# A two-layer graph network on eight cores: biases of the last layer written into PSUM by ScalarE, and the last stage taken block by block

## Chip, cores and metric

One Trainium2 chip, eight cores that run the same program on different data and never talk to each other. The metric is the device time in microseconds (us) of the slowest core, as the median of several executions. Each core has TensorE (PE; its weight loads are shown as PEld), VectorE (DVE), ScalarE (ACT), GpSimd (POOL) and the queue engine SyncE (SP). The trace holds one execution.

## What is computed

Sixteen graphs of 512 nodes with 384 features, two per core, go through two graph layers. The first is made of two attention steps (layers 0 and 1 of its weights); the second is the one that the change touches. Its reference, cut to what matters:

```python
u = einsum('bld,bmd->blm', h, h) / sqrt(d)
delta = softmax(u) * adjacency
attn = delta / (sum(delta, axis=2) + 1e-10)
h_left  = h @ W_left.T  + b_left
h_self  = h @ W_self.T  + b_self
h_right = h @ W_right.T + b_right
attn_left  = where(j > i, attn, 0);  attn_right = where(j < i, attn, 0)
ctx = attn_left @ h_left + diag(attn)[..., None] * h_self + attn_right @ h_right
o = (ctx - mu) / sqrt(var + 1e-12) * gamma + beta
x = x + relu(o)          # mu, var over the features of a row
```

All of it is in fp32; h is a normalised and clamped x.

## The kernel before

**Stages.** Work is cut into six stages s: 0 to 3 are the first layer (two attention steps on each of the two graphs), 4 and 5 are the second layer on graph 0 and graph 1. Rows of a graph are four blocks b of 128 nodes, features three chunks k of 128. Each engine has one instruction list, written out by hand, and the engines meet through semaphores.

**Precision.** Every fp32 operand is split into a high part (written by ACT) and the rest, the low part (written by DVE or POOL). A product is three matmuls: high by high, high by low, low by high (`mm3`, lines 718 to 721).

**Names.** `t` are the transposed features of a stage (PE transposes `xhat`, ACT writes `ht_hi`, DVE `ht_lo`); `hl`, `hr` and `hs` are the left, right and own values, nine matmuls for a block; `c` is the context, ctx with a row sum beside it, fifteen matmuls for a block in stages 4 and 5. All of them are written into four PSUM banks, `ring`, that go round in the order of `ring_jobs`: a job may start when the job four places earlier has been read. Scores lie in four further banks (`score`), the attention weights in `td`, `d_hi` and `d_lo`.

**Bias.** In stages 4 and 5 the three biases are added by PE: before the nine matmuls of a block stands a tenth, `add_bias` (line 793), which multiplies a constant block by `bias_rows` and opens the sum.

**Left values.** In stage 4 PE waits for all features, high and low, and then makes `hl` block by block. In stage 5 `values_outer` (lines 808 to 828) writes the four biases first, each when its bank is free, and then goes chunk by chunk over all four blocks, with the transposes of the attention weights of stage 4 (`turn`, line 992) between the chunks.

**The end.** PE makes the four contexts of stage 4 with the `turn`s of stage 5 between them, then `hr` for four blocks, `hs` for four blocks, and the four contexts of stage 5 (lines 1037 to 1047). DVE, in step with the contexts of stage 4, makes the weights of stage 5 (`weight_of`) and takes each context row block: adds the own value, forms sums and moments (`soft_row`, lines 1213 to 1235). Afterwards come the low parts of `hr`, the scale of graph 0 (`soft_scale`) and `centre` (line 1167) of its four blocks. The last stretch on DVE is set by a string, `TURNS`, which weaves eight generators: `affine` of graph 0 (`n`), the rows of graph 1's blocks (`0` to `3`), and others. The rest of the final rows is shared out: ACT clamps graph 0's rows (line 706), POOL adds them to x (line 427), and for blocks 0 and 1 of graph 1 ACT and POOL do scale, shift, clamp and part of the additions (lines 435, 437, 578, 713). SP sends graph 0 in one transfer and graph 1 in four.

Of the kernel before, what the change touches and what calls it, by code (L numbers as in the profile page):

```python
# [24 lines left out]
ALU = mybir.AluOpType  # L25
ACT = mybir.ActivationFunctionType
# [16 lines left out]


TURNS = "nnnn00000000101010111112121212c2223232323c2323333r333"

V_LIN, V_LN_A, V_LN_B, V_LEFT, V_RIGHT, V_SELF, V_GAMMA, V_BETA = 0, 2, 3, 4, 5, 6, 7, 8
# [6 lines left out]
def ring_jobs():  # L54
# [25 lines left out]
    add("hr", 5, range(NB))  # L80
    add("hs", 5, range(NB))
    add("c", 5, range(NB))
# [4 lines left out]
JOB_AT = {n: job for job, n in JOBS.items()}  # L87

# [12 lines left out]
SHARED = {2: [2, 3], 3: [3], 5: [0, 1]}  # L101
# [7 lines left out]
def gnn_kernel(nc, x_in, adj_in, adjt_in, w_in, vec_in, lnab_in, out):  # L109
    with ExitStack() as ctx:  # L110
# [94 lines left out]
        value_biased = sem("value_biased")  # L205
        values_copied = sem("values_copied")
# [10 lines left out]
        normed = sem("normed")  # L217
# [3 lines left out]
        out_ready_pool = sem("out_ready_pool")  # L221
# [20 lines left out]
        clamped = sem("clamped")  # L242
# [72 lines left out]
        def _(sp):  # L315
# [47 lines left out]
            for n, b in enumerate((0, 2, 1, 3)):  # L363

                if n == 0:
                    sp.wait_ge(out_ready_pool, 1)
                else:
                    sp.wait_ge(out_ready[1], n)
                sp.dma_start(out[1, b * P:(b + 1) * P, :], xres[1][:, b, :]).then_inc(out_done, 16)
# [4 lines left out]
        def _(pool):  # L374
# [48 lines left out]
            def add_rows(q, b):  # L423

                x = q % 2
                pool.wait_ge(clamped, count(q - 4, b))
                pool.tensor_tensor(xres[x][:, b, :], rows_of[q][:, b, :], xres[x][:, b, :],
                                   ALU.add).then_inc(out_ready_pool if x else out_ready[0], 1)

            def scale_and_shift(q, b):  # L430

                gain, bias = (V_LN_A, V_LN_B) if q < 4 else (V_GAMMA, V_BETA)
                block = rows_of[q][:, b, :]
                pool.wait_ge(normed_act, shared_number(q, b))
                pool.tensor_tensor(block, block, vec[:, gain, :], ALU.mult).then_inc(scaled, 1)
                pool.wait_ge(scaled, shared_number(q, b))
                pool.tensor_tensor(block, block, vec[:, bias, :], ALU.add).then_inc(shifted, 1)
# [48 lines left out]
            for b in range(NB):  # L486
                add_rows(4, b)
            scale_and_shift(5, 0)
            add_rows(5, 0)
            scale_and_shift(5, 1)  # L490


        @block.scalar
        def _(act):
# [22 lines left out]
            def values_hi(s, name, hi, ks=range(NB)):  # L517
                for k in ks:
# [4 lines left out]
                    else:  # L523
                        act.wait_ge(ring_full, job(name, s, k))
                        act.activation(hi[:, k, 0:H], bank(name, s, k)[:, 0:H], ACT.Copy).then_inc(value_hi, 1)

# [149 lines left out]
            context_rows(3)  # L676
            upper_scores(4, 0)
            upper_scores(4, 1)
            shared_norms(3)
            for k in range(NB):  # L680
                copy_values(k)
                values_hi(4, "hr", hr_hi[0], [k])
            self_values(4, [0, 1])
            pre_norm(5, xhat)
            self_values(4, [2])
            for k in range(NC):
                feature_hi(5, k)
# [20 lines left out]
            for b in SHARED[5]:  # L708
                act.wait_ge(context_scaled, 4 + b + 1)
                context_norm(5, b).then_inc(normed_act, 1)  # L710
                if b == 0:
                    act.wait_ge(shifted, shared_number(5, b))
                    act.activation(rows_of[5][:, b, :], rows_of[5][:, b, :], ACT.Relu).then_inc(clamped, 1)
# [3 lines left out]
        def _(pe):  # L717
            def mm3(dst, a, b, start, stop):
                pe.matmul(dst, a[0], b[0], start=start, stop=False)  # L719
                pe.matmul(dst, a[0], b[1], start=False, stop=False)  # L720
# [855 lines left out]
```

## Time and profile before

| what | value |
|---|---|
| median of 3 executions | 267.07 us (267.02 to 267.36) |
| profiled execution | 266.86 us, of which the span from first to last instruction on the slowest core is 265.3 us |
| PE busy | 248.6 us of the span |
| DVE, ACT, POOL busy | 168.2, 110.0 and 122.2 us |
| last PE instruction starts | before 253.0 us |
| DVE starts its last instruction | 262.50 us |

Busy time is an average over stages with different limits. All eight cores lie between 264.4 and 265.3 us. The 1.6 us between span and time lie outside the instructions. In a line of the timeline the first number is the start from the beginning of the span, the second the duration; where several instructions are merged the duration is that of all, and in brackets stands idle time of the engine before it with what ended it. Consecutive matmuls overlap, so the distance of their starts, not their duration, is what one more of them costs.

### The profile page before, as it was taken

What the parts mean: (1) busy time and instruction counts of PE and PEld (TensorE: products, weight loads), DVE (VectorE), ACT (ScalarE), POOL (GpSimd) and SP (SyncE); (2) the same over time, 40 slices, a digit from 0 to 9 for tenths busy, and PEclk for the clock granted to TensorE, in tenths of its full rate; (3) what the DMA queues carried; (4) which work ended last, traced back from release to release, by engine and by line L of the source; (5) the groups of instructions that cost most, each with busy time, mean ns of one, the idle gap of its engine ahead of it and who ended that gap; (6) DMA issues with size and microseconds to landing.
All of it is one profiled execution on the core that took longest, in us unless ns stands there. A gap on an engine that the chain in (4) does not pass through costs nothing.

```text
span 265.3 us, 4903 instructions; the slowest of 8 cores (264.4 to 265.3 us)
## 1 busy us (share of the span) xinstructions
PE 248.6 (94%) x1438; PEld 235.8 (89%) x1438; DVE 168.2 (63%) x508; ACT 110.0 (41%) x201; POOL 122.2 (46%) x136
## 2 busy tenths in 40 slices
PE   5999999999999999999999999999999999999910
PEld 5998899899999899998998998999998999999900
DVE  1654765254756324668458988838948658765895
ACT  2453325733374522474624118722545644324110
POOL 2179016852089600095610718993339544403460
PEclk9999999999999999999999999999999999999995
DMA  5997008833000200000030000000000000000302
GB/s 127 255 316 274 1 4 217 278 91 90 0 2 0 89 2 1 0 4 0 0 91 1 0 0 2 1 0 2 0 2 4 0 2 0 1 2 0 119 31 89
DMA packets 4729, 13.94 MB, mean 53 GB/s; under 512 B 608, under 2 KB 2656, under 8 KB 4448
## 3 DMA queue, kind: packets, MB, share of 16 engines
q1 hardware_dynamic: 4272, 13.05, 16.3%
q10 hardware_dynamic: 432, 0.59, 0.9%
q8 instruction: 12, 0.20, 0.3%
q14 instruction: 13, 0.11, 0.1%
HBM read 12.06 MB, written 1.57 MB: 51 GB/s over the span
## 4 chain that ended last, share of the span: by engine, by line
PE 89%; DVE 5%; issue 4%; POOL 1%; ACT 0%; DVEq 0%; POOLq 0%; ACTq 0%
PE ring L719 15%; PE ring L721 15%; PE ring L720 15%; PE score L720 6%; PE score L719 6%; PE score L721 6%; PE score L998 3%; PE ring L776 3%; PE ring L775 3%; PE ring L779 3%; PE ring L903 2%; PE ring L793 2%; PE score L992 1%; DVE ht_lo L1294 1%; PE ring L838 1%
## 5 line engine op out<-in xcount | busy, mean ns | idle before, releaser
L412 POOL TENSOR_TENSOR td<-td,adjt 128x512 f32<-128x512 f32 x13 | 16.6, 1299 | 60.8 <-ACT td L539 60.8
L406 POOL TENSOR_TENSOR d_lo<-td,d_hi 128x512 fp32r<-128x512 f32 (+1 forms) x22 | 30.3, 1393 | 14.9 <-ACT d_hi L568 14.9
L721 PE MATMUL ring<-w_hi,ht_lo 128*128 128x384 f32 x96 | 32.4, 337 | 0.0
L719 PE MATMUL ring<-w_hi,ht_hi 128*128 128x384 f32 x96 | 32.3, 337 | 0.0
L720 PE MATMUL ring<-w_lo,ht_hi 128*128 128x384 f32 x96 | 32.2, 335 | 0.0
L1310 DVE TENSOR_TENSOR mix<-ring,mix 128x512 fp32r<-128x512 f32 x24 | 15.8, 687 | 23.6 <-ACT mix L515 23.6
L719 PE MATMUL score<-mix,ht_hi 128*128 128x384 f32 (+1 forms) x96 | 29.9, 311 | 0.0
L721 PE MATMUL score<-mix,ht_lo 128*128 128x384 f32 (+1 forms) x96 | 29.6, 308 | 0.0
L720 PE MATMUL score<-mix,ht_hi 128*128 128x384 f32 (+1 forms) x96 | 29.6, 308 | 0.0
L719 PE MATMUL ring<-hl_hi,d_hi 128*128 128x386 f32 x84 | 28.7, 342 | 0.0
L721 PE MATMUL ring<-hl_hi,d_lo 128*128 128x386 f32 x84 | 28.5, 340 | 0.0
L720 PE MATMUL ring<-hl_lo,d_hi 128*128 128x386 f32 x84 | 28.5, 339 | 0.0
L393 POOL TENSOR_TENSOR w_lo<-w_stage,w_hi 128x384 fp32r<-128x384 f32 x21 | 21.3, 1045 | 5.7 <-ACT w_hi L501 5.7
L568 ACT ACTIVATE d_hi<-td 128x512 fp32r<-128x512 f32 (+1 forms) x24 | 15.7, 667 | 17.1 <-POOL td L412 9.0
L515 ACT ACTIVATE mix<-ring 128x512 fp32r<-128x512 f32 x24 | 13.5, 599 | 20.3 <-PE ring L721 14.9
L574 ACT ACTIVATE xhat<-ring,small 128x384 f32<-128x384 f32 x16 | 9.3, 582 | 23.4 <-DVE small L1145 23.4
L719 PEld LDWEIGHTS score<-mix,ht_hi 128*128 128x128 f32 x96 | 18.1, 188 | 0.3
L720 PEld LDWEIGHTS score<-mix,ht_hi 128*128 128x128 f32 x96 | 18.0, 188 | 0.1
L721 PEld LDWEIGHTS ring<-w_hi,ht_lo 128*128 128x128 f32 x96 | 18.0, 188 | 0.0
L720 PEld LDWEIGHTS ring<-w_lo,ht_hi 128*128 128x128 f32 x96 | 18.0, 188 | 0.0
L719 PEld LDWEIGHTS ring<-w_hi,ht_hi 128*128 128x128 f32 x96 | 18.0, 188 | 0.0
L721 PEld LDWEIGHTS score<-mix,ht_lo 128*128 128x128 f32 x96 | 18.0, 188 | 0.0
(185 smaller groups left out, 629.2 us busy)
## 6 DMA issues: line engine op xcount, KB each, us to landing
w_stage<-in_w SPq DMA_DIRECT2D x7, 576.0 KB, 4.7
adjt<-in_adjt SPq DMA_DIRECT2D x2, 1024.0 KB, 10.3
adjn<-in_adj SPq DMA_DIRECT2D x2, 640.0 KB, 12.0
vec<-in_vec SPq DMA_DIRECT2D x1, 960.0 KB, 13.2
xres<-in_x SPq DMA_DIRECT2D x2, 384.0 KB, 9.2
out<-xres SPq DMA_DIRECT2D x1, 768.0 KB, 3.7
out<-xres SPq DMA_DIRECT2D x4, 192.0 KB, 1.9
adjt<-in_w SPq DMA_DIRECT2D x1, 576.0 KB, 10.8
```

What stands on the lines that cost most here:

```text
L393: pool.tensor_tensor(w_lo[:, n % 3, k, :], stage_of(n)[:, k, :], w_hi[:, n % 3, k, :].bitcast(F32), ALU.subtract).then_inc(w_lo_done, 1)
L406: pool.tensor_tensor(d_lo[:, J, 0:w], td[:, J, 0:w], d_hi[:, J, 0:w].bitcast(F32), ALU.subtract).then_inc(weight_lo, 1)
L412: pool.tensor_tensor(td[:, J, 0:S], td[:, J, 0:S], adjt[s % 2][:, J, :], ALU.mult).then_inc(weight_done, 1)
L515: act.activation(hi[:, k, :], bank(name, s, k)[:, :], ACT.Copy).then_inc(mixed_hi, 1)
L568: act.activation(d_hi[:, J, 0:w], td[:, J, 0:w], ACT.Copy).then_inc(weight_hi, 1)
L574: act.activation(rows_of[q][:, b, :], bank("c", q, b)[:, 0:H], ACT.Copy, scale=rden[:, b:b + 1]).then_inc(context_read, 1)
L719: pe.matmul(dst, a[0], b[0], start=start, stop=False)
L720: pe.matmul(dst, a[0], b[1], start=False, stop=False)
L721: return pe.matmul(dst, a[1], b[0], start=False, stop=stop)
L775: pe.matmul(bank(name, s, c)[:, :], w[0], high, start=k == 0, stop=False)
L776: pe.matmul(bank(name, s, c)[:, :], w[1], high, start=False, stop=False)
L1310: dve.tensor_tensor(lo[:, k, :], bank(name, s, k)[:, :], hi[:, k, :].bitcast(F32), ALU.subtract).then_inc(mixed_lo, 1)
```

## The change

Five edits:

- `hr` and `hs` of stages 4 and 5 lose their bias matmul. ACT copies the bias row (`vec`) into the bank ahead of time (`seed`), and the nine matmuls add onto it. `hl` keeps its bias matmul.
- Block 0 of `hl` does its six matmuls with high features first: in stage 4 in a function of its own, `values_high_first`; in stage 5 inside `values_outer`, between the first and the second bias.
- The last stage goes block by block on PE: `hr`, `hs` and context of block 0, then of block 1, and so on. The term with the block's own right values comes last in its context, and alone waits for their low part.
- DVE makes `centre` of graph 0's blocks 0 to 2 inside the loop of stage 4's contexts. Only the low part of block 0 of `hr` is made ahead of the last stretch, those of blocks 1 to 3 inside it, at the steps `LOW_STEPS`.
- ACT and POOL have no part in the final rows any more. DVE does the affine and the addition of all eight row blocks; those of graph 0, eight instructions, are woven into the work on block 0 of graph 1 (`first_graph_rows`).

```diff
-    add("hr", 5, range(NB))
-    add("hs", 5, range(NB))
-    add("c", 5, range(NB))
+    for b in range(NB):
+        for name in ("hr", "hs", "c"):
+            add(name, 5, [b])
...
+            def seed(name, s, k):
+                what, q, c = JOB_AT[JOBS[name, s, k] - 4]
...
+                bias = V_RIGHT if name == "hr" else V_SELF
+                act.activation(bank(name, s, k)[:, 0:H], vec[:, bias, :], ACT.Copy).then_inc(seeded, 1)
...
             for J in range(NB):
                 weight_hi_of(5, J)
-            values_hi(5, "hr", hr_hi[1])
-            self_values(5)
+                if J > 1:
+                    seed(("hr", "hs")[J - 2], 5, 0)
             for b in range(NB):
-                act.wait_ge(normed, b + 1)
-                act.activation(rows_of[4][:, b, :], rows_of[4][:, b, :], ACT.Relu).then_inc(clamped, 1)
...
+                values_hi(5, "hr", hr_hi[1], [b])
+                if b < NB - 1:
+                    seed("hr", 5, b + 1)
+                self_values(5, [b])
+                if b < NB - 1:
+                    seed("hs", 5, b + 1)
...
-            values(4, "hl", 0)
+            values_high_first(4, "hl", 0, 0)
+            values(4, "hl", 0, range(1, NB))
...
-            values(5, "hr", 1)
-            values(5, "hs", 2)
-            context(5)
+            for b in range(NB):
+                values(5, "hr", 1, [b])
+                values(5, "hs", 2, [b])
+                context(5, [b])
...
             for b in range(NB):
                 weight_of(5, b)
+                if b > 0:
+                    dve.wait_ge(dve_chain, moments_done[b - 1])
+                    centre(4, b - 1)
                 finish(soft_row(4, b))
-            values_lo(5, "hr", hr_lo[1], hr_hi[1])
+            values_lo(5, "hr", hr_lo[1], hr_hi[1], [0])
...
-            for turn in TURNS:
-                next(turns[turn], None)
+            first_rows = first_graph_rows()
+            for b in range(NB):
+                for step, _ in enumerate(soft_block(b)):
+
+                    next(first_rows, None)
+                    if b < NB - 1 and step == LOW_STEPS[b]:
+                        values_lo(5, "hr", hr_lo[1], hr_hi[1], [b + 1])
```

The order of instructions at three places. On PE, the start of stage 5's left values. Before, the four bias matmuls (L793) stand ahead of all others; L819 and L820 use high features, L825 low ones:

```order
L793 MATMUL ring<-bias_rows,minus_r 128x384 [waits w_lo_done,ht_lo_done]
L793 MATMUL ring<-bias_rows,minus_r 128x384 [waits ht_lo_done] x2
L793 MATMUL ring<-bias_rows,minus_r 128x384 [waits self_copied]
L819 MATMUL ring<-w_hi,ht_hi 128x384 [waits ht_hi_done]
L820 MATMUL ring<-w_lo,ht_hi 128x384
```

And now, at the same place:

```order
L795 MATMUL ring<-bias_rows,minus_r 128x384 [waits w_lo_done,ht_lo_done]
L831 MATMUL ring<-w_hi,ht_hi 128x384 [waits ht_hi_done]
L832 MATMUL ring<-w_lo,ht_hi 128x384
L831 MATMUL ring<-w_hi,ht_hi 128x384 [waits ht_hi_done]
L832 MATMUL ring<-w_lo,ht_hi 128x384
L831 MATMUL ring<-w_hi,ht_hi 128x384 [waits ht_hi_done]
L832 MATMUL ring<-w_lo,ht_hi 128x384
L795 MATMUL ring<-bias_rows,minus_r 128x384 [waits ht_lo_done] x2
L795 MATMUL ring<-bias_rows,minus_r 128x384 [waits self_copied]
```

Six matmuls of block 0 moved ahead of the second bias.

On ACT, the end of the program. Before, the four high parts of stage 5's weights (`d_hi`), then the four right values (`ht_hi`), the four own values (`adjn`), and the final rows:

```order
L568 ACTIVATE d_hi<-td 128x640 [waits weight_done,ring_full] x4
L525 ACTIVATE ht_hi<-ring 128x384 [waits ring_full] x4
L590 ACTIVATE adjn<-ring 128x384 [waits ring_full] x4
L706 ACTIVATE xhat<-xhat 128x384 [waits normed] x4
L578 ACTIVATE adjt<-adjt,small 128x384 [waits context_scaled]
```

And now; a row with `ring<-vec` is a seed:

```order
L568 ACTIVATE d_hi<-td 128x640 [waits weight_done,ring_full] x3
L525 ACTIVATE ring<-vec 128x384 [waits soft_read]
L568 ACTIVATE d_hi<-td 128x640 [waits weight_done,ring_full]
L525 ACTIVATE ring<-vec 128x384 [waits soft_read]
L509 ACTIVATE ht_hi<-ring 128x384 [waits ring_full]
L525 ACTIVATE ring<-vec 128x384 [waits soft_read]
L590 ACTIVATE adjn<-ring 128x384 [waits ring_full]
L525 ACTIVATE ring<-vec 128x384 [waits value_lo_dve]
```

The seed of the first `hs` block now stands behind the fourth `d_hi`, which waits for DVE's last weights.

On DVE, block 0 of graph 1, after the change. L1206 and L1212 on `xhat` are graph 0's affine and addition, L1338 is the low part of the next `hr` block, and the rows on `small` are the chain of an inverse square root:

```order
L1201 SCALAR_TENSOR_TENSOR adjt<-adjt,moments,vec 128x384
L1123 TENSOR_SCALAR small<-small 128x1 [waits dve_chain]
L1124 TENSOR_SCALAR small<-small 128x1
L1206 SCALAR_TENSOR_TENSOR xhat<-xhat,small,vec 128x384
L1338 TENSOR_TENSOR ht_lo<-ring,ht_hi 128x384 [waits value_hi]
L1127 TENSOR_SCALAR small<-small 128x1 [waits dve_chain]
L1212 SCALAR_TENSOR_TENSOR xres<-xhat,xres 128x384 [waits dve_chain]
L1128 SCALAR_TENSOR_TENSOR small<-small 128x1 [waits dve_chain]
L1212 SCALAR_TENSOR_TENSOR xres<-xhat,xres 128x384 [waits dve_chain]
```

Before, the four affines stood ahead of the first row of graph 1 and the four additions were POOL's.

## Rows read from the trace of the kernel before

**Rows 1.** The page: busy us, share of the span and instructions of each engine.

```profile
PE 248.6 (94%) x1438; PEld 235.8 (89%) x1438; DVE 168.2 (63%) x508; ACT 110.0 (41%) x201; POOL 122.2 (46%) x136
```

**Rows 2.** Stretches: length, busy time per engine (instructions), granted clock, DMA share, GB/s.

```profile
228.20:242.20 14.00, 14.00 (x81) 14.00 (x81) 9.52 (x31) 4.18 (x8) 1.85 (x2) 1.00 0.01 2
242.20:253.00 10.80, 10.57 (x61) 10.26 (x59) 7.63 (x31) 2.85 (x6) 5.56 (x6) 1.00 0.20 73
253.00:265.30 12.30, 0.00 (x0) 0.00 (x0) 9.22 (x34) 1.23 (x2) 3.65 (x4) 0.68 0.18 65
```

**Rows 3.** Chain that ended last: last matmul of context 0, first DVE step.

```profile
244.69 0.19 PE ring L721
244.97 0.61 DVE adjt L1221
```

**Rows 4.** Timeline: stage 4's left values and the low parts that context 3 needs.

```profile
162.27 0.41 PE L793 MATMUL ring<-bias_rows,minus_r 128*128 128x384 f32 x1 [0.63 <-DVE ht_lo L1294]
163.96 5.00 POOL L400 TENSOR_TENSOR hl_lo<-pt,hl_hi 128x384 fp32r<-128x384 f32 x4
```

**Rows 5.** Timeline: normalised rows, transposes and high features of stage 5.

```profile
195.04 1.25 DVE L1125 TENSOR_SCALAR xhat<-xres,moments,small 128x384 f32<-128x384 f32 x3
196.47 1.47 PE L903 MATMUL ring<-ident,xhat 128*128 128x128 f32 x12
198.11 1.58 ACT L508 ACTIVATE ht_hi<-ring 128x512 fp32r<-128x512 f32 x3 [0.89 <-PE ring L903]
```

**Rows 6.** Timeline of PE: biases of stage 5's left values, the matmul behind them.

```profile
199.65 0.41 PE L793 MATMUL ring<-bias_rows,minus_r 128*128 128x384 f32 x1
...
200.84 0.59 PE L793 MATMUL ring<-bias_rows,minus_r 128*128 128x384 f32 x2 [0.19 <-DVE ht_lo L1294]
201.27 0.38 PE L819 MATMUL ring<-w_hi,ht_hi 128*128 128x384 f32 x1
```

**Rows 7.** Timeline: stage 5's weights on DVE, first low part on POOL, last high on ACT.

```profile
219.03 0.69 DVE L1379 TENSOR_TENSOR td<-score,adjt 128x512 f32<-128x512 f32 x1 [0.77 <-PE score L992]
221.24 1.56 POOL L406 TENSOR_TENSOR d_lo<-td,d_hi 128x640 fp32r<-128x640 f32 x1 [5.20 <-ACT d_hi L568]
221.91 0.69 DVE L1379 TENSOR_TENSOR td<-score,adjt 128x512 f32<-128x512 f32 x1 [0.31 <-DVE moments L1107]
228.02 0.69 DVE L1379 TENSOR_TENSOR td<-score,adjt 128x512 f32<-128x512 f32 x1 [0.66 <-DVE moments L1107]
229.27 0.74 ACT L568 ACTIVATE d_hi<-td 128x640 fp32r<-128x640 f32 x1 [2.49 <-DVE unread L1382]
```

**Rows 8.** Timeline of DVE: first low part, graph 0's scale and affines, graph 1's chains.

```profile
230.76 0.56 DVE L1317 TENSOR_TENSOR ht_lo<-ring,ht_hi 128x384 fp32r<-128x384 f32 x1 [0.17 <-DVE moments L1107]
...
236.37 0.15 DVE L1208 SCALAR_TENSOR_TENSOR small<-small 128x4 f32<-128x4 f32 x1
...
240.53 2.21 DVE L1172 SCALAR_TENSOR_TENSOR xhat<-xhat,small,vec 128x384 f32<-128x384 f32 x4 [0.18 <-DVE small L1084]
...
246.65 0.66 DVE L1242 SCALAR_TENSOR_TENSOR small<-moments,small 128x1 f32<-128x1 f32 x1
...
248.31 0.16 DVE L1095 SCALAR_TENSOR_TENSOR small<-small 128x1 f32<-128x1 f32 x1
...
260.45 0.16 DVE L1095 SCALAR_TENSOR_TENSOR small<-small 128x1 f32<-128x1 f32 x1
...
262.50 0.56 DVE L1178 SCALAR_TENSOR_TENSOR xres<-adjt,xres 128x384 f32<-128x384 f32 x1
```

**Rows 9.** Timeline of ACT: its cheapest and dearest row of this shape nearby.

```profile
242.70 1.75 ACT L706 ACTIVATE xhat<-xhat 128x384 f32<-128x384 f32 x4
250.38 0.71 ACT L578 ACTIVATE adjt<-adjt,small 128x384 f32<-128x384 f32 x1 [5.92 <-DVE small L1256]
```

**Rows 10.** Timeline: a small DVE step and the POOL instruction beside it.

```profile
251.23 1.01 POOL L435 TENSOR_TENSOR adjt<-adjt,vec 128x384 f32<-128x384 f32 x1 [3.94 <-ACT adjt L578]
251.38 0.86 DVE L1095 SCALAR_TENSOR_TENSOR small<-small 128x1 f32<-128x1 f32 x1
```

More of the change, by code:

```diff
@@ L87 @@
 JOB_AT = {n: job for job, n in JOBS.items()}
+SEEDS = ([("hr", 4, k) for k in range(NB)] + [("hs", 4, k) for k in range(NB)] +
+         [("hr", 5, 0), ("hs", 5, 0), ("hr", 5, 1), ("hs", 5, 1), ("hr", 5, 2), ("hs", 5, 2), ("hr", 5, 3), ("hs", 5, 3)])
 def value_number(s, name, k):
@@ L525, in values_hi @@
                         act.activation(hi[:, k, 0:H], bank(name, s, k)[:, 0:H], ACT.Copy).then_inc(value_hi, 1)
+            def seed(name, s, k):
+                what, q, c = JOB_AT[JOBS[name, s, k] - 4]
+                if what == "c" and q < 4:
+                    act.wait_ge(context_read, count(q, c))
+                elif what == "c":
+                    act.wait_ge(soft_read, count(q - 4, c))
+                elif (what, q) == ("hr", 4):
+                    act.wait_ge(value_hi, value_number(q, what, c) + 1)
+                elif what == "hr":
+                    act.wait_ge(*value_low(q, what, c))
+                else:
+                    act.wait_ge(self_copied, count(q - 4, c))
+                bias = V_RIGHT if name == "hr" else V_SELF
+                act.activation(bank(name, s, k)[:, 0:H], vec[:, bias, :], ACT.Copy).then_inc(seeded, 1)
             def copy_values(k):
@@ L676, in _ @@
             context_rows(3)
+            for k in range(NB):
+                seed("hr", 4, k)
             upper_scores(4, 0)
@@ L682, in _ @@
                 values_hi(4, "hr", hr_hi[0], [k])
+                if k < NB - 1:
+                    seed("hs", 4, k)
             self_values(4, [0, 1])
@@ L685, in _ @@
             self_values(4, [2])
+            seed("hs", 4, NB - 1)
             for k in range(NC):
@@ L799, in values, with values_high_first, first_block_high @@
                 for b in bs:
-                    wait_bank(name, s, b)
-                    if s >= 4:
-                        add_bias(s, name, slot, b)
+                    if name in ("hr", "hs"):
+                        pe.wait_ge(seeded, SEEDS.index((name, s, b)) + 1)
+                    else:
+                        wait_bank(name, s, b)
+                        if s >= 4:
+                            add_bias(s, name, slot, b)
                     for k in range(NC):
                         m = mm3(bank(name, s, b)[:, 0:H], feat(s, k, b * P, (b + 1) * P), weight(slot, k),
-                                k == 0 and s < 4, k == NC - 1)
+                                k == 0 and s < 4, k == NC - 1, name in ("hr", "hs"))
                     m.then_inc(ring_full, 1)
+            def values_high_first(s, name, slot, b):
+                wait_weight(s, slot)
+                pe.wait_ge(bias_ready, 1)
+                wait_bank(name, s, b)
+                add_bias(s, name, slot, b)
+                first_block_high(s, name, slot, b, range(NC))
+                for k in range(NC):
+                    wait_feat(s, k)
+                    m = pe.matmul(bank(name, s, b)[:, 0:H], feat(s, k, b * P, (b + 1) * P)[1], weight(slot, k)[0],
+                                  start=False, stop=k == NC - 1)
+                m.then_inc(ring_full, 1)
+            def first_block_high(s, name, slot, b, ks):
+                for k in ks:
+                    wait_feat_hi(s, k)
+                    high = feat(s, k, b * P, (b + 1) * P)[0]
+                    pe.matmul(bank(name, s, b)[:, 0:H], high, weight(slot, k)[0], start=False, stop=False)
+                    pe.matmul(bank(name, s, b)[:, 0:H], high, weight(slot, k)[1], start=False, stop=False)
             def values_outer(s, name, slot, ks, parts=(0, 1)):
@@ L814, in values_outer @@
                         add_bias(s, name, slot, b)
+                        if b == 0:
+                            first_block_high(s, name, slot, 0, range(NC))
                 for k in ks:
-                    wait_feat_hi(s, k)
-                    for b in range(NB if 0 in parts else 0):
+                    for b in range(1, NB if 0 in parts else 1):
                         high = feat(s, k, b * P, (b + 1) * P)[0]
```

99 lines of the change are left out of this document (35 added, 64 removed).

## The prediction

> **What bounds the kernel now.** I read the page first, then the stretches, then the chain that ended last. By the page PE is the bound: it works 94% of the span [rows 1]. The stretches say that this holds only up to 253.0 us: in the 12.3 us behind it PE runs nothing and DVE is busy 9.22 us [rows 2]. The chain leaves PE earlier still: it goes over to DVE at 244.97, as soon as context 0 of stage 5 is there (last matmul at 244.69), and stays on DVE [rows 3] up to the addition that starts at 262.50 and takes 0.56 [rows 8], so 263.06. The remaining 2.2 us of the 265.3 us span are the last transfer. So two things set the time: when DVE can begin on context 0, and how long its list of 18.1 us is from there on. When PE ends is of no account by itself. Ahead of the end, PE counts where its own work and not a wait is the limit; three waits lie near the change [rows 4 to 6].
>
> **The change part by part.** I count in the clock of the trace before.
>
> *Biases.* Of 24 bias matmuls 16 go, for four `hr` and four `hs` blocks in each of stages 4 and 5. The stretch 228.2 to 242.2 is `hr` and `hs` of stage 5, 80 matmuls with eight biases in 14.0 us [rows 2], so one more matmul is 0.175 us. Seven biases ahead of stage 5's transposes are 1.23 us of PE, the eight at the end 1.40.
>
> *Left values of stage 4.* The 0.63 us in which PE waited for DVE's low features [rows 4] is filled by matmuls on high features. But 40 matmuls on, at 162.27 + 7.0 = 169.3, context 3 starts, and it needs low parts that POOL ends at 163.96 + 5.00 = 168.96 [rows 4]. So 0.3 us come through, with 0 and 0.8 as ends; I take the POOL row.
>
> *Transposes of stage 5.* PE comes there 1.23 + 0.3 earlier, at 194.9 instead of 196.47 [rows 5]. It then waits: the last normalised block is done at 195.04 + 1.25 = 196.29, or 196.0 with the 0.3 above, and only then can the last three of the twelve transposes go. Before, the twelve ended at 197.94 and ACT began 0.17 later, at 198.11. Three transposes behind 196.1 end near 196.7, so ACT begins at 196.85: 1.25 us earlier. Ends: 0.3, if ACT is still at its seeds then, and 1.5, if nothing waits.
>
> *Left values of stage 5.* Four biases took from 199.65 to 201.27, 1.62 us for 0.70 us of work, since each waited for DVE's low features [rows 6]. Six high matmuls, 1.05 us, now stand behind the first bias. By then the second and third bank are free, so the rest follows closely: first bias 0.25, then 9 x 0.175, makes 1.83 us instead of 1.62, with 1.05 us less to do afterwards. Gain 0.85; ends 0 and 0.92, the idle time there was. PE's waits with a releaser behind 155 us are those of rows 4 and 6 alone, and ACT, DVE and POOL between here and the contexts of stage 4 work on what PE hands them, so all of it moves: 1.25 + 0.85 = 2.1 us earlier. I count on in the old clock and take the 2.1 off at the end.
>
> *Seeds.* No row writes PSUM from ACT. The nearest rows of the shape are 0.44 us (four in 1.75) and 0.71 us [rows 9]; I take 0.45, because a seed is a plain copy as the first is nearly. Sixteen are 7.2 us on an engine that is busy 4.18 of 14.0 us [rows 2], and cost nothing except where one stands behind something late. That is the seed of the first `hs` of stage 5, behind the fourth `d_hi`. That `d_hi` started 1.25 us after DVE's last weights (229.27 against 228.02 [rows 7]).
>
> *`centre` inside the loop.* Such a step holds the next one back by 0.53 us (four in 2.21, the last 0.61 [rows 8]). Weights 0 to weights 1 took 2.88 us, from 219.03 to 221.91 [rows 7]; the next two rounds now take 3.41. The last weights start at 219.03 + 2.88 + 6.82 = 228.73 instead of 228.02. The old loop has 0.35 us more idle time ahead of the last weights than ahead of the second (0.66 against 0.31); if that comes back, it is 229.08. So `d_hi` is at 229.98, the seed 0.66 behind it, done at 231.1. PE has ended `hr` block 0 (228.2 + 9 x 0.175) at 229.8 and waits 1.4 us: all that the eight biases gave back. Then `hs` takes 1.6 and the context, at 0.178 for each of 15 matmuls, 2.67 (60 in the 10.6 busy us of the next stretch [rows 2]); DVE, 0.28 behind the last start [rows 3], can take context 0 at 235.6 instead of 244.97.
>
> *DVE up to there.* The first low part of `hr` started 230.76 - 228.02 = 2.74 us after the last weights; now a `centre` is between: 228.73 + 3.27 = 232.0. It takes 0.48 until the next start. The scale of graph 0 went from 236.37 to 240.53 [rows 8] with four `centre`s in it; three are gone, each worth 0.53 less the 0.2 of a dependent step's wait that it filled: 4.16 - 1.0 = 3.15. So DVE is free at 235.65, at the same time as context 0.
>
> *DVE behind it.* One block alone: from row sum to the step at 248.31 it took 3.34 us, of which 0.50 was one small step that lasted 0.66 instead of 0.16; `centre` in that chain adds 0.33, as it fills waits; from the same step of block 3 (260.45) to the end (263.06) 2.61, less 0.27 for an addition of another block inside: 2.84 + 0.33 + 2.34 = 5.5 us. A low part inside adds 0.2. Block 0 has graph 0's eight steps too, 4 x 0.53 + 4 x 0.47 = 4.0, of which 1.2 fall into waits: 8.5. Together 8.5 + 5.7 + 5.7 + 5.5 = 25.4, more than the 18.1 before, because ACT and POOL did part of it. End: 235.65 + 25.4 = 261.05, 2.0 us ahead of 263.06.
>
> *Does PE hold DVE up?* Context 1 needs its low part at 240.8, and DVE has it at 235.65 + 4.7 = 240.3. Context 2 needs it at 246.6, and DVE, behind through block 0, has it at 247.7: PE waits 1.1 us. Context 3 is ready at 254.6, DVE comes for it at 255.55. So PE has 1 us in hand.
>
> *Sum.* 2.0 + 2.1 = 4.1, less 0.2 for half of the loop's unexplained 0.35: 3.9 us. The profiled execution's 266.86 becomes 262.96. The median is 0.2 above that execution, so I put the median at **263.2 us**.
>
> **The rivals.**
>
> *PE sets the end (260.5).* If DVE is through block 0 quicker, each context waits only for PE: from context 0, 33 matmuls or 5.82 us a block, the last ready for DVE at 253.1, plus 5.5 makes 258.6, or 256.5 with the 2.1 off, 6.6 us ahead. For it speaks that a later block takes DVE 5.7, about what it takes PE; against it, that eight more steps stand in block 0 and nowhere else.
>
> *The gain ahead of the end is lost (265.0).* If seeds come late at stage 5's transposes, ACT's high features start only 0.3 us earlier, and the six high matmuls meet biases that wait no more. Then 2.0 - 0.2 + 0.3 = 2.1 us remain: 264.8 in the profiled execution. For it speaks that ACT gets three instructions for a block where it had two; against it, that a third of 0.45 us fits into the 1.6 us that PE takes for a block.
>
> *Slower (267.9): DVE held by POOL.* A small DVE step that started at 251.38 lasted 0.86 us, to 252.24, which is when the POOL instruction of 251.23 ended [rows 10]. The `centre`s now stand in the loop in which POOL makes `d_lo`. By my times they just miss it: POOL's first ran from 221.24 to 222.80, and the first `centre` comes about 1 us behind the weights of 221.91, at 222.9 [rows 7]; the others come later in their rounds. If all three meet it from its start, each is held by 1.56: 4.7 us later at 235.65, against the 3.9 won, or 0.8 us slower. It decides from 3.9 us of holding on. The Trainium skill has this as a rule (SBUF — State Buffer, "Who interferes with whom"): a DVE instruction with two SBUF inputs and a GpSimd instruction that reads SBUF exclude each other, and the second waits for the first to end. The trace agrees, with those 0.86 us. `centre` reads two SBUF operands, so by the rule it would be held if it met one.
>
> **How the numbers follow.** The forecast as worked out: 0.74. PE sets the end: 0.08. Gain ahead lost: 0.12. Slower: 0.04. No change, by parts of the last two: 0.02. The forecast's own range is 262.3 to 264.2: 0.35 for the loop, 0.4 for the transposes, 0.5 for DVE's list of 40 steps. The range for 8 in 10 reaches up to the lost gain and not down to PE's bound: 261.8 to 265.0. About 0.2% (0.5 us) is what a measurement of this kernel can tell from no change; faster by more 0.94, within 0.02, slower 0.04.
>
> **What would show each step.** ACT's first high features of stage 5 about 1.25 us earlier (196.85); DVE's first weights of stage 5 about 2.1 earlier (216.9); a wait of PE of about 1.4 us for the seed ahead of the first `hs` of stage 5, and one of about 1.1 us for DVE ahead of the last term of context 2; DVE without idle time from 233.6 to the end at about 259.1; POOL empty from about 230.5. The prediction is wrong if DVE waits for PE in the last stage, if `centre` lasts over 0.7 us, or if the high features start less than 0.6 us earlier.

## The result, and the profile after

| | before | after |
|---|---|---|
| median | 267.04 us (4 executions) | 264.02 us (4 executions, 263.90 to 264.19) |
| ratio, 95% interval | 1 | 0.9885 [0.9868, 0.9902] |
| profiled execution, span | 266.86, 265.3 us | 263.9, 262.2 us |
| DVE's last operation ends | 263.06 us | 259.98 us |

The change saves 3.0 us; 3.9 were forecast. On the page PE has its 16 matmuls less, DVE and ACT a little more work, POOL 9 us less [rows 1]:

```profile
PE 245.7 (94%) x1422; PEld 232.4 (89%) x1422; DVE 170.8 (65%) x515; ACT 112.8 (43%) x210; POOL 113.0 (43%) x127
```

The next rows answer to [rows 4]: the low parts on POOL, and PE's first matmul of context 3, in the timeline.

```profile
164.13 5.00 POOL L397 TENSOR_TENSOR hl_lo<-pt,hl_hi 128x384 fp32r<-128x384 f32 x4
169.49 0.41 PE L721 MATMUL ring<-hl_hi,d_hi 128*128 128x386 f32 x1 [0.74 <-POOL hl_lo L397]
```

PE's wait of 0.63 us ahead of the left values is gone, and a wait of 0.74 us for POOL stands 40 matmuls later. To [rows 5, 6] answer, in the timeline of stage 5, the normalised rows, the transposes, the high features, the biases, and at 208.22 the last weights of stage 4:

```profile
195.23 1.25 DVE L1159 TENSOR_SCALAR xhat<-xres,moments,small 128x384 f32<-128x384 f32 x3
195.96 1.55 PE L937 MATMUL ring<-ident,xhat 128*128 128x128 f32 x12 [0.46 <-DVE xhat L1159]
197.39 1.58 ACT L492 ACTIVATE ht_hi<-ring 128x512 fp32r<-128x512 f32 x3 [0.32 <-PE ring L937]
198.93 0.41 PE L795 MATMUL ring<-bias_rows,minus_r 128*128 128x384 f32 x1
200.22 0.69 PE L795 MATMUL ring<-bias_rows,minus_r 128*128 128x384 f32 x3
208.22 0.69 DVE L1400 TENSOR_TENSOR td<-score,adjt 128x512 f32<-128x512 f32 x1 [0.24 <-DVE unread L1403]
```

From the normalised rows to the high features it is 2.16 us instead of 3.07, and the three later biases stand together, with no wait between them. The loop and what follows it (to [rows 7, 8]): first and last weights of stage 5, a `centre` (L1201), the fourth `d_hi`, the seed of the first `hs` (L525), PE's first matmul on it, the first low part, and DVE's start on context 0.

```profile
217.44 0.69 DVE L1400 TENSOR_TENSOR td<-score,adjt 128x512 f32<-128x512 f32 x1 [0.77 <-PE score L1026]
227.15 0.69 DVE L1400 TENSOR_TENSOR td<-score,adjt 128x512 f32<-128x512 f32 x1 [0.31 <-DVE moments L1141]
228.16 0.62 DVE L1201 SCALAR_TENSOR_TENSOR xhat<-xhat,moments,vec 128x384 f32<-128x384 f32 x1
228.40 0.74 ACT L568 ACTIVATE d_hi<-td 128x640 fp32r<-128x640 f32 x1 [2.29 <-DVE unread L1403]
229.04 0.47 ACT L525 ACTIVATE ring<-vec 128x384 f32<-128x384 f32 x1
229.66 0.41 PE L721 MATMUL ring<-w_hi,ht_hi 128*128 128x384 f32 x1 [1.49 <-ACT ring L525]
230.43 0.56 DVE L1338 TENSOR_TENSOR ht_lo<-ring,ht_hi 128x384 fp32r<-128x384 f32 x1 [0.17 <-DVE moments L1141]
234.25 0.61 DVE L1255 SCALAR_TENSOR_TENSOR adjt<-adjn,small,ring 128x384 f32<-128x384 f32 x1 [0.38 <-PE ring L723]
```

Behind that DVE waits for no other engine. Its blocks begin at 234.25, 242.66, 248.75 and 254.48 and end at 259.98. In the rows below, L1255 starts a block, L1131 and L1206 are two dependent steps near its end that wait 0.18 us for the step before, and L1212 is a block's last addition. Seven such waits of 0.18 us stand bare, with no independent operation in them, in the four blocks (the first at 241.46, the last at 258.70); three are shown.

```profile
242.66 0.61 DVE L1255 SCALAR_TENSOR_TENSOR adjt<-adjn,small,ring 128x384 f32<-128x384 f32 x1
...
246.47 0.27 DVE L1131 TENSOR_SCALAR small<-small 128x1 f32<-128x1 f32 x1 [0.18 <-DVE small L1129]
...
247.19 0.62 DVE L1206 SCALAR_TENSOR_TENSOR adjt<-adjt,small,vec 128x384 f32<-128x384 f32 x1 [0.18 <-DVE small L1132]
248.28 0.56 DVE L1212 SCALAR_TENSOR_TENSOR xres<-adjt,xres 128x384 f32<-128x384 f32 x1 [0.47 <-DVE adjt L1206]
248.75 0.61 DVE L1255 SCALAR_TENSOR_TENSOR adjt<-adjn,small,ring 128x384 f32<-128x384 f32 x1
...
258.70 0.62 DVE L1206 SCALAR_TENSOR_TENSOR adjt<-adjt,small,vec 128x384 f32<-128x384 f32 x1 [0.18 <-DVE small L1132]
259.42 0.56 DVE L1212 SCALAR_TENSOR_TENSOR xres<-adjt,xres 128x384 f32<-128x384 f32 x1
```

The 0.47 ahead of 248.28 is odd: between the same two operations 0.10 us pass in the other blocks (258.70 + 0.62 to 259.42). PE's waits from 150 us on, by what ended them (total, times, longest):

```profile
PE ring L721 <- ACT ring L525: 1.5, 1, 1.5
PE ring L721 <- DVE ht_lo L1338: 1.2, 1, 1.2
PE ring L721 <- POOL hl_lo L397: 0.7, 1, 0.7
PE ring L937 <- DVE xhat L1159: 0.5, 1, 0.5
```

### The profile page after: what moved, and what is told of

The parts are those of the page before. It is cut to its first block, busy times and chain, and to the rows that moved or that the text cites. A ratio compares the mean times of both kernels' runs of the same rounds, so it can differ in the third digit from the quotient of the medians.

```text
span 262.2 us, 4905 instructions; the slowest of 8 cores (261.5 to 262.2 us)
## 1 busy us (share of the span) xinstructions
PE 245.7 (94%) x1422; PEld 232.4 (89%) x1422; DVE 170.8 (65%) x515; ACT 112.8 (43%) x210; POOL 113.0 (43%) x127
## 4 chain that ended last, share of the span: by engine, by line
PE 70%; DVE 12%; issue 9%; DMA 4%; POOL 2%; ACT 2%; DVEq 1%; SPq 0%; ACTq 0%; POOLq 0%
PE ring L721 12%; PE ring L723 11%; PE ring L722 11%; PE score L722 6%; PE score L723 6%; PE score L721 6%; PE ring L778 3%; PE ring L777 3%; PE ring L781 3%; PE ring L937 3%; DMA td<-in_w 2%; POOL hl_lo L397 2%; DVE stats L1136 2%; DMA xres<-in_x 1%; DVE adjt L1255 1%
## 5 line engine op out<-in xcount | busy, mean ns | idle before, releaser
L721 PE MATMUL ring<-w_hi,ht_hi 128*128 128x384 f32 x93 | 31.6, 339 | 1.5 <-ACT ring L525 1.5
L723 PE MATMUL ring<-w_hi,ht_lo 128*128 128x384 f32 x93 | 31.3, 337 | 0.0
L722 PE MATMUL ring<-w_lo,ht_hi 128*128 128x384 f32 x93 | 31.1, 335 | 0.0
L721 PEld LDWEIGHTS ring<-w_hi,ht_hi 128*128 128x128 f32 x93 | 17.4, 188 | 1.8 <-issue 1.8
L539 ACT ACTIVATE td<-td 128x512 f32<-128x512 f32 x16 | 9.8, 628 | 18.7 <-DVE td L1383 10.9
```

Source lines behind the costliest of these rows:

```text
L539: act.activation(td[:, J, 0:S], td[:, J, 0:S], ACT.Exp).then_inc(exp_done, 1)
L721: pe.matmul(dst, a[0], b[0], start=start, stop=False, skip_group_check=onto_seed)
L722: pe.matmul(dst, a[0], b[1], start=False, stop=False, skip_group_check=onto_seed)
L723: return pe.matmul(dst, a[1], b[0], start=False, stop=stop, skip_group_check=onto_seed)
```

## The experiments

All edits are to the changed kernel; ratios are to the kernel before on the same chip, where the changed kernel has 0.9885. One per cent is 2.67 us. The changed kernel's own ratio is uncertain too (0.9868 to 0.9902), so the times tell two kernels apart from some 0.6 us on, 0.8 us where an interval is wide; below that the traces decide.

**Stage 5's biases back on PE.** Its seeds are taken out and its eight bias matmuls come back.

```diff
-                if J > 1:
-                    seed(("hr", "hs")[J - 2], 5, 0)
...
-                if b < NB - 1:
-                    seed("hr", 5, b + 1)
...
-                    if name in ("hr", "hs"):
+                    if (name, s, b) in SEEDS:
                         pe.wait_ge(seeded, SEEDS.index((name, s, b)) + 1)
```

> The changed kernel (264.0 us) with the eight bias matmuls of stage 5's right and own values back on TensorE and stage 5's eight seeds gone; all else stays. Theory A (the end is set by VectorE's list from context 0 on, and by when that list begins): TensorE works 1.4 us more, but the wait of 1.5 us for the seed ahead of the first own-value block is gone, so context 0 comes about 1.4 us earlier than VectorE can take it; VectorE's 0.38 us wait ahead of its first row of graph 1 goes. 263.8 us, between 263.5 and 264.1. Theory B (matmuls saved at the end are the gain): 8 x 0.175 = 1.4 us slower, 265.4 us.

Measured: 265.36 us, 0.9879 [0.9864, 0.9894]. No loss: these eight matmuls cost nothing where they stood, since PE without them, in the changed kernel, waits 1.49 us for a seed.

**Stage 4's biases back on PE.** The same for the eight of stage 4.

```diff
-            for k in range(NB):
-                seed("hr", 4, k)
...
-                if k < NB - 1:
-                    seed("hs", 4, k)
...
-            seed("hs", 4, NB - 1)
```

> The changed kernel with the eight bias matmuls of stage 4's right and own values back on TensorE and stage 4's eight seeds gone. Theory A: seven of them lie ahead of stage 5's transposes; the high features of stage 5 started 0.72 us earlier in the trace (0.88 with the 0.16 us by which that execution ran late from the start), limited by VectorE's normalised rows, and that is what is lost: 264.9 us, between 264.7 and 265.1. Theory B: all eight count in full, 265.4 us. Theory C (this shift is lost before the end): 264.0 us.

Measured: 266.39 us, 0.9917 [0.9904, 0.9931], 0.85 us more than the changed kernel. Its timeline, normalised rows and high features:

```profile
196.94 1.25 DVE L1153 TENSOR_SCALAR xhat<-xres,moments,small 128x384 f32<-128x384 f32 x3
200.02 1.58 ACT L491 ACTIVATE ht_hi<-ring 128x512 fp32r<-128x512 f32 x3 [0.89 <-PE ring L931]
```

3.08 us apart, as in the kernel before. The biases were worth their time only here.

**Stage 5's left values in the old order.**

```diff
-                        if b == 0:
-                            first_block_high(s, name, slot, 0, range(NC))
                 for k in ks:
-                    for b in range(1, NB if 0 in parts else 1):
+                    wait_feat_hi(s, k)
+                    for b in range(NB if 0 in parts else 0):
```

> The changed kernel with stage 5's left values in the old order: four biases first, then chunk by chunk over four blocks. Theory A: the shift of the trace grew from 0.72 us at the high features of stage 5 to 1.59 us at stage 5's scores, so 0.87 us is lost: 264.9 us, between 264.6 and 265.1. Rival: what TensorE gains there it loses again in waits for the attention weights, 264.0 us.

Measured: 266.18 us, 0.9911 [0.9898, 0.9925], 0.7 us more. In its timeline the step from the high features to the last weights of stage 4 takes 11.67 us, against 208.22 - 197.39 = 10.83 in the changed kernel: 0.84.

```profile
199.11 1.58 ACT L492 ACTIVATE ht_hi<-ring 128x512 fp32r<-128x512 f32 x3 [0.31 <-PE ring L936]
210.78 0.69 DVE L1399 TENSOR_TENSOR td<-score,adjt 128x512 f32<-128x512 f32 x1 [0.24 <-DVE unread L1402]
```

**Stage 4's left values in the old order.**

```diff
-            values_high_first(4, "hl", 0, 0)
-            values(4, "hl", 0, range(1, NB))
+            for k in range(NC):
+                wait_feat(4, k)
+            values(4, "hl", 0)
```

> One part undone: the left values of stage 4 are multiplied as before, each block's high and low passes together once all features are there; all else is as in the changed kernel. Theory A, read from the trace of the changed kernel: this part is worth nothing, because the context product that follows waits for POOL's last low part of stage 3 either way (that low part ends at 169.13 us in the changed kernel, at 168.96 in the kernel before, and the product starts 0.36 to 0.39 us behind it); the time is that of the changed kernel, 0.9885 of the kernel before, within 0.1 us, and TensorE's wait of 0.74 us ahead of the third context goes back to the left values. Theory B, the step as predicted: 0.3 us more, a ratio of 0.9896.

Measured: 264.25 us, 0.9877 [0.9863, 0.9890]: nothing lost. B's 0.9896 lies outside by less than the changed kernel's ratio is uncertain, so the trace has to decide. In its timeline PE comes to context 3 without a wait, 0.42 us behind POOL's end at 169.55, where the changed kernel came 0.36 behind 169.13:

```profile
164.54 5.01 POOL L397 TENSOR_TENSOR hl_lo<-pt,hl_hi 128x384 fp32r<-128x384 f32 x4
169.97 0.39 PE L721 MATMUL ring<-hl_hi,d_hi 128*128 128x386 f32 x1
```

**The last stage in the old order on PE.** All right values, all own values, then the four contexts; biases on PE, the low parts of the right values all ahead of the blocks; otherwise DVE keeps its new list.

```diff
-            for b in range(NB):
-                values(5, "hr", 1, [b])
-                values(5, "hs", 2, [b])
-                context(5, [b])
+            values(5, "hr", 1)
+            values(5, "hs", 2)
+            context(5)
```

> The changed kernel with the last stage on TensorE in the old order (four right, four own, four contexts, with the eight biases on TensorE as in e1_bias5), the low parts of all four right values ahead of VectorE's scale as before, and VectorE's new list behind it. Theory A: VectorE gets context 0 at about 243.2 us (244.97 before, less the 1.76 us by which TensorE reaches the right values earlier) instead of 234.25, its list takes about 25.1 us from there, so 268.3 and with the last transfer 270.5 us of span: 272.2 us, between 271 and 273, slower than before the change. Theory B (the gain comes from fewer matmuls and from filled waits, the block order is of little account): 265 to 266 us.

Measured: 273.59 us, 1.0187 [1.0173, 1.0201], 8.1 us more than the changed kernel and slower than the kernel before. DVE, ready with its scale, waits for context 0:

```profile
245.11 0.61 DVE L1247 SCALAR_TENSOR_TENSOR adjt<-adjn,small,ring 128x384 f32<-128x384 f32 x1 [5.64 <-PE ring L716]
```

So PE's order by blocks pays for everything that DVE took over from ACT and POOL. Up to 1.4 us of the 8.1 can be the eight biases, which in this order all stand ahead of context 0 (8 x 0.175).

**First own seed ahead of the last upper half.**

```diff
-                if J > 1:
-                    seed(("hr", "hs")[J - 2], 5, 0)
+                if J == 2:
+                    seed("hr", 5, 0)
+                    seed("hs", 5, 0)
```

> The changed kernel with the seed of stage 5's first own-value block moved on ScalarE ahead of the fourth high part of the attention weights. Theory A: TensorE's wait of 1.5 us goes, context 0 comes 1.4 us earlier, but VectorE is free only at about 234.0 us instead of its start at 234.25: 263.8 us, between 263.5 and 264.0. Theory B (TensorE sets the end): 1.4 us faster, 262.6 us.

Measured: 265.47 us, 0.9871 [0.9846, 0.9896]: within the measurement no change. PE's wait of 1.49 us goes, but DVE's own scale is not done sooner (table below):

```profile
235.73 0.61 DVE L1256 SCALAR_TENSOR_TENSOR adjt<-adjn,small,ring 128x384 f32<-128x384 f32 x1 [0.32 <-PE ring L724]
```

The row puts the idle 0.32 us down to PE, but here PE's last matmul of context 0 starts at 233.60, 2.1 us ahead. With all four edits (below) the same 0.32 us are put down to DVE's own last step of the scale. So of the 0.38 us ahead of context 0 in the changed kernel, PE accounts for 0.06.

**The first graph's operations dealt out over blocks 0 to 2.** `first_rows` yields four scalings and four additions of 128x384; the changed kernel takes one at each of block 0's first eight steps. In this run row block 0 of the first graph is scaled with a value that block 0 of the second has begun to overwrite, so that part of the output is not the reference's.

```diff
-                    next(first_rows, None)
+                    if step in (4, 6, 8):
+                        next(first_rows, None)
```

> The changed kernel with the eight steps of graph 0's rows spread over blocks 0, 1 and 2 of graph 1 (three, three, two) instead of all in block 0. Theory A: VectorE's list stays as long, since each step fills one wait of about 0.15 us wherever it stands; TensorE's wait of 1.2 us for VectorE's low part in context 2 goes, with no effect on the end: 264.0 us, between 263.7 and 264.3. Theory B (TensorE's waits set the end): 1.2 us faster, 262.8 us.

Measured: 264.44 us, 0.9831 [0.9808, 0.9853]. My theory that a filler is worth the same anywhere fell. B's size was nearer, but not its reason: in the changed kernel DVE already waits for no other engine in these blocks. What changed is the number of bare waits, three instead of seven, and the list from context 0 to the end takes 24.74 us, as good as in the next run; that the two ratios differ is within their intervals.

**The same with the scale kept.** The steps are 2, 6 and 8 instead of 4, 6 and 8, so every block is scaled with its own value.

```diff
-                    next(first_rows, None)
+                    if step in (2, 6, 8):
+                        next(first_rows, None)
```

> The first graph's eight operations of 128x384 are dealt out over VectorE's blocks 0 to 2 of the last stage, at the third, seventh and ninth step of each, and no longer at the first eight steps of block 0; here each block of the first graph is scaled before its scale is overwritten, unlike in the earlier spread. Theory A, formed after that run: what counts is how many waits between dependent small operations stay bare. In the changed kernel seven of 0.18 us stand bare in the last stage, in the earlier spread three; so VectorE's list shortens by 4 x 0.18 = 0.7 us and the time falls by that, to a ratio of 0.9858. The idle 0.37 us of block 1 may go or stay on top: 0.9845 if it goes. Theory B, the one held before: each operation fills one wait wherever it stands, no change, 0.9885.

Measured: 263.56 us, 0.9854 [0.9841, 0.9867], 0.8 us less than the changed kernel; A is right. Its timeline has the start of block 0, the three bare waits, and the last addition:

```profile
235.36 0.61 DVE L1255 SCALAR_TENSOR_TENSOR adjt<-adjn,small,ring 128x384 f32<-128x384 f32 x1 [0.37 <-PE ring L723]
...
253.43 0.62 DVE L1206 SCALAR_TENSOR_TENSOR adjt<-adjt,small,vec 128x384 f32<-128x384 f32 x1 [0.18 <-DVE small L1132]
...
258.12 0.27 DVE L1131 TENSOR_SCALAR small<-small 128x1 f32<-128x1 f32 x1 [0.18 <-DVE small L1129]
...
258.84 0.62 DVE L1206 SCALAR_TENSOR_TENSOR adjt<-adjt,small,vec 128x384 f32<-128x384 f32 x1 [0.18 <-DVE small L1132]
259.56 0.56 DVE L1212 SCALAR_TENSOR_TENSOR xres<-adjt,xres 128x384 f32<-128x384 f32 x1
```

From 235.36 to 260.12 are 24.76 us, against 25.73 in the changed kernel: four waits of 0.18, and the odd idle time, which shows nowhere here; together they would be 1.08 us, and 0.97 came.

**No wait for the moments ahead of the next weights.** In the loop the row's last wait (0.31 us ahead of each of three weights) is left to the `centre` that needs it.

```diff
-                finish(soft_row(4, b))
+                row = soft_row(4, b)
+                for _ in range(3):
+                    next(row)
+                if b == NB - 1:
+                    finish(row)
```

> The changed kernel without one wait on VectorE: in the loop of stage 4's contexts it no longer waits for the moments of a block before the next block's attention weights (0.31 us, three times); the step that needs the moments waits for them itself. Theory A: last attention weights, last high part, seed, context 0 and VectorE's free time all move 0.93 us: 263.1 us, between 262.9 and 263.4. Theory B (TensorE sets the end): the seed's wait shrinks by 0.9 us too, so 263.1 us as well; this run measures the size and not which.

Measured: 264.96 us, 0.9850 [0.9828, 0.9873], 0.9 us less, the size expected. But the trace has 0.7 of it, and in other places than theory A (table below): context 0 comes 0.43 us earlier and not 0.93, since the odd idle time now stands in the loop (0.41 us ahead of the last weights), and the list behind context 0 is 0.29 shorter without it.

**The three centrings back behind the loop.**

```diff
-                if b > 0:
-                    dve.wait_ge(dve_chain, moments_done[b - 1])
-                    centre(4, b - 1)
...
-            next(scaling)
-            centre(4, NB - 1)
+            for b in range(NB):
+                next(scaling)
+                centre(4, b)
```

> The changed kernel with the centre step of graph 0's blocks 0 to 2 back out of the loop, into the chain of the scale, where each fills a wait of 0.2 us. Theory A: the last attention weights come 1.06 us earlier and with them the seed and context 0; VectorE's scale gets 1.0 us longer while its loop gets 1.6 shorter, so its free time moves 0.6 us and its start 0.8 us: 263.3 us, between 263.1 and 263.5. Rival (the centre steps are free in the loop, where VectorE would only wait): slower by 1.0 us, 265.0 us.

Measured: 265.36 us, 0.9867 [0.9843, 0.9890]. Less by 0.5 us, but the interval takes in no change; the rival's +1.0 is out. In the trace nothing is won up to context 0; the list behind it is 0.3 us shorter, as the odd idle time is back in the loop (0.66 us ahead of the last weights, as in the kernel before).

**All four at once.** The seed early, the first graph dealt out with its scale kept, no wait for the moments, and the centrings behind the loop, in one kernel.

> Four edits together on the changed kernel: the first graph's operations dealt out over blocks 0 to 2 (as in the run before this one), no wait for the moments ahead of the next weights in the loop, the first three centrings back behind the loop, and the seed of the first own values ahead of the last upper half. Theory A, the gains add: 0.94 + 0.48 + 0.37 + 0.7 = 2.5 us less than the changed kernel, a ratio of 0.9792. Theory B: the loop's edits only bring TensorE to the first context sooner, and VectorE, which then has the centrings after the loop, comes to it last, so that of those three only the largest counts: 0.94 + 0.7 = 1.6 us less, a ratio of 0.9824. The trace tells them apart: by B, VectorE starts the first context without a wait for TensorE.

Measured: 263.17 us, 0.9836 [0.9822, 0.9849]: 1.3 us less than the changed kernel. Against the dealing out alone it is 0.4 us less, which the intervals cannot tell from nothing. A falls. Its timeline, first weights, context 0, a row to come back to, and the last addition:

```profile
218.11 0.69 DVE L1401 TENSOR_TENSOR td<-score,adjt 128x512 f32<-128x512 f32 x1 [0.77 <-PE score L1027]
...
234.31 0.62 DVE L1256 SCALAR_TENSOR_TENSOR adjt<-adjn,small,ring 128x384 f32<-128x384 f32 x1 [0.32 <-DVE small L1119]
...
249.10 0.18 DVE L1142 BATCH_NORM_AGGREGATE moments<-stats 128x2 f32<-128x6 f32 x1 [0.40 <-DVE small L1265]
...
258.88 0.56 DVE L1213 SCALAR_TENSOR_TENSOR xres<-adjt,xres 128x384 f32<-128x384 f32 x1
```

B's 0.9824 lies inside the interval, and as B says, DVE comes to context 0 behind its own scale and no longer waits for PE. The pieces of the runs, in us, each from such rows:

| kernel | first weights to context 0 | context 0 to DVE's end |
|---|---|---|
| changed kernel | 16.81 | 25.73 |
| own seed early | 16.73 | 25.70 |
| no wait for moments | 16.38 | 25.44 |
| centrings behind the loop | 16.83 | 25.41 |
| dealt out, scale kept | 16.79 | 24.76 |
| all four | 16.20 | 25.13 |
| three waits more | 16.80 | 25.71 |

Of the three edits to the way up to context 0 only 0.6 us come through, and the list is 0.37 longer than with the dealing out alone, which is the odd idle time again, now at 249.10.

**Three satisfied waits more on DVE**, between the row maxima of stage 5.

```diff
             for J in range(NB):
+                if J > 0:
+                    dve.wait_ge(exp_done, count(4, NB - 1))
                 maximum(5, J)
```

> The changed kernel with three waits more on VectorE, all long satisfied, between the row maxima of the last stage, some 35 us ahead of the idle 0.37 us that stands before the residual of block 1 in the changed kernel (0.47 us there, 0.1 in other blocks). Theory A: the idle time belongs to a place in VectorE's list of instructions (counted from its start, waits included), not to the work that stands there; so it stays at that place, and as the work behind the three waits has moved three places down the list, it now stands ahead of the scaling one operation earlier: 0.54 us there, of which 0.18 is the ordinary wait, and 0.1 before the residual. Theory B: it belongs to the residual of block 1, or to what other engines do at that moment, and stays before it. The time is that of the changed kernel, 0.9885 of the kernel before, within 0.1 us, by both.

Measured: 264.57 us, 0.9889 [0.9875, 0.9902], no change. The idle time stands one operation earlier, as A has it: 0.54 ahead of the scaling, and 0.10 ahead of the addition of block 1.

```profile
248.20 0.62 DVE L1206 SCALAR_TENSOR_TENSOR adjt<-adjt,small,vec 128x384 f32<-128x384 f32 x1 [0.54 <-DVE small L1132]
248.92 0.56 DVE L1212 SCALAR_TENSOR_TENSOR xres<-adjt,xres 128x384 f32<-128x384 f32 x1
```

## Why the prediction came out as it did

| step | forecast | measured |
|---|---|---|
| stage 4's left values: later work earlier by | 0.3 | 0 (normalised rows 0.19 late) |
| normalised rows to high features | 2.11 | 2.16 |
| stage 5's left values: gain | 0.85 | 0.84 |
| first weights of stage 5 earlier by | 2.1 | 1.59 |
| first to last weights | 9.70, or 10.05 with the idle time | 9.71 |
| PE's wait for the seed | 1.4 | 1.49 |
| last weights to DVE's start on context 0 | 6.92 | 7.10 |
| DVE's four blocks | 8.5, 5.7, 5.7, 5.5 | 8.41, 6.09, 5.73, 5.50 |
| PE's wait for a low part in context 2 | 1.1 | 1.23 |
| DVE's end earlier by | 3.9 | 3.08 |

**The mechanism held:** the end is DVE's list behind context 0, PE is not waited for there, the gain at stage 5's transposes and left values moves the rest, and what the biases of the last stage give back PE spends waiting for a seed. Of the 3.08 us at DVE's end, 1.59 come ahead of the first weights, from stage 4's missing biases and from stage 5's left values (0.85 and 0.7 us in the runs that undo them). The other 1.5 come at the end, where the order of PE, not the missing biases, brings them (the run in the old order). What DVE's taking over from ACT and POOL costs or brings by itself is not shown: no run gives that work back under the new order.

**Where it was short by 0.8 us.** First, "So 0.3 us come through" for stage 4's left values was 0. The step set PE's arrival at 169.3 against the end of POOL's row at 168.96 and took the difference for slack. But PE starts 0.36 us behind POOL's end (164.13 + 5.00, then 169.49), so there was none; the old order of these values costs nothing. With the normalised rows 0.19 us late this is the 0.5 missing at the first weights; 0.15 of the 0.19 this execution brought along from ahead of the first edit (PE's last matmul before the changed left values starts at 161.36 before and at 161.51 after). Second, DVE's list: 25.4 was forecast and 25.73 measured; 0.37 of it is the odd idle time in block 1, which the kernel before had in its loop (0.66 against 0.31 [rows 7]). The forecast left it there and counted half; it moved. So the loop came out 0.17 better than the forecast and block 1 0.4 worse. Third, 0.18 us at the start of context 0. DVE's wait for its own last step of the scale is 0.32 us there (the run with the seed early), where the forecast, going by the wait ahead of the four affines [rows 8], had 0.18; PE adds 0.06. PE was that late because a row was misread: 244.69 [rows 3] is not where the last matmul of context 0 starts, which the timeline has at 244.53, so DVE follows it by 0.44 us and not by 0.28.

**The rivals.** PE did not set the end: DVE waits for it nowhere behind 234.25. The gain ahead was not lost, 1.59 of 2.1 us came. DVE held by POOL did not happen: the `centre`s started at 221.34, 224.75 and 228.16 and took 0.62, 0.61 and 0.62 us, while POOL ran from 219.65 to 221.20, 222.45 to 224.01, 225.87 to 227.44 and 229.28 to 230.84. So none met it, by 0.1 us in the nearest case, and the rule of the Trainium skill on that port (SBUF — State Buffer, "Who interferes with whom") had nothing to act on; no run here tests it beyond [rows 10].

**Where the eight steps stand matters.** The forecast's term for block 0 was about right (8.5, measured 8.41). What fell is the theory held ahead of the first spread, that a filler is worth the same wherever it stands: the first eight steps of block 0 have more fillers than waits, while one wait at that block's end and six in blocks 1 to 3 stay bare. Dealing the fillers out saved 0.8 us.

## What to carry to other kernels

Where the end is one engine's list, count its bare waits block by block, and give independent work to the blocks that lack it rather than to the first one that can take it. Where two engines' arrivals differ by less than some 0.4 us, don't take the difference between one's end and the other's start for slack: look up in the trace how long a hand-over between these two lasts. Where one row's idle time has several waits behind it, don't trust the one that it names before looking when that engine was done. Undo the parts one at a time: here eight of 16 removed matmuls and one of two new orders of the left values were worth nothing, and the order by blocks, with the list that DVE now has, more than twice the whole gain.

## What the runs showed of the hardware

**An idle time that mostly keeps its place in the list.** Counted from the start of DVE's program, waits included, the odd 0.36 us stands at instruction 940 of the changed kernel and of seven of its variants (941 with the three waits more), whatever is there. It is the addition of block 1 with stage 4's biases back, with either stage's left values in the old order, and with the seed early; in the old order on PE it is the scaling ahead of that addition, as with the three waits; with all four edits it is a step of block 2. In the kernel before, and in the two runs that leave the loop three instructions shorter, it stands at instruction 815 or 816, the last weights of the loop. So in these kernels it goes with the place in the list and not with the work, and its time in the span runs from 228 to 258 us. The place alone does not decide: in the two runs that deal out the first graph's operations the list is as long as the changed kernel's, and the operation at 940 (at 248.95 in the run with the scale kept) follows without a gap. What sets the idle time off is open. The Trainium skill (Runtime: NRT & Kernel Launch, "Instruction fetch mechanics") says that an engine's instructions are brought in blocks by a DMA queue of their own while it runs, at a cost that is mostly hidden. The page of the profile does list two queues of kind instruction, with 12 and 13 packets; that this idle time is such a fetch was not tried.

**A seed.** ACT's copy of 128x384 from SBUF into PSUM takes 0.47 to 0.50 us where it stands alone, and two on end 0.89 (in the run with the seed early); the estimate was 0.45.
